# Nine full expert tiles listed from eight chunks, and some of them run between the router's steps of the last chunk

## The edit

A first table (`early_table`) is built in 13 parts during the last aggregation iteration, from the counts of the first eight chunks: it lists nine (`EARLY`) tiles that are already full. SyncE loads their rows when those eight chunks' rows are scattered. Five of these tiles in layer 1 (eight steps of the loop each) and eight in layer 2 (four steps each) run inside the loop body that holds the last chunk's router steps; GpSimd scatters two and seven of them there. `make_table` lists the other 18 (`LATE`) behind. Layer 2's weights and layer 1's tile halves get buffers of their own over `mabs`. Layer 1's shared MLP of the last two chunks moves behind all its tiles, and the first adjacency loads of layer 2 move between tile loads 9 to 14. The running sum over experts takes three wide steps in place of seven narrow ones.

```diff
+SEEN = CH - 2
+EARLY = -(-(2 * SEEN * CW - E * (TILE - 1)) // TILE)
+LATE = TILES - EARLY
+TILE_STEPS = (8, 4)
+BESIDE = (5, 8)
...
     def a_pipeline(eng, iteration):
+
         for k in range(CH):
             iteration(k, True, k >= 1, k >= 2)
-        iteration(CH, False, True, True)
-        iteration(CH + 1, False, False, True)
+        iteration(CH, False, True, False)
...
+    def beside(layer, s):
+
+        i, q = divmod(s, TILE_STEPS[layer])
+        return (layer * TILES + i if 0 <= i < BESIDE[layer] else None), q
+
+    def rows_seen(layer):
+
+        return 16 * 2 * (layer * NB + SEEN * TB)
...
         def load_tile(t):
 
             layer = tile_layer(t)
+            if t % TILES == 0:
+                sp.wait_ge(table_made, 2 * layer + 1)
+                sp.wait_ge(rows_scattered, rows_seen(layer))
+            if t % TILES == EARLY:
+                sp.wait_ge(table_made, 2 * layer + 2)
+                sp.wait_ge(rows_scattered, 16 * 2 * NB * (layer + 1))
...
+        for t in range(WB_BUFS):
+            load_tile(t)
         sp.wait_ge(edges_read, edges_done(CH - 1, CH - 1))
         sp.wait_ge(cols_added, cols_done(CH - 1, CH - 1))
         sp.wait_ge(m_made, CH * NB)
-        for l in range(5):
-            sp.dma_start(ring[:, l, :], adj_in[0, :, l * LB * CW:(l + 1) * LB * CW]).then_inc(ring_landed[l], 16)
...
-        sp.wait_ge(table_made, 1)
-        sp.wait_ge(rows_scattered, 16 * 2 * NB)
-        for t in range(TILES):
+        for t in range(WB_BUFS, TILES):
             load_tile(t)
+            if EARLY <= t < EARLY + 5:
+                l = t - EARLY
+                sp.dma_start(ring[:, l, :], adj_in[0, :, l * LB * CW:(l + 1) * LB * CW]).then_inc(ring_landed[l], 16)
...
+                if k == CH - 1 and s == STEPS - 1:
+                    turn_in(0)
+                if k == CH:
+                    tile_beside(0, s)
...
+        def tile_beside(layer, s):
+
+            t, q = beside(layer, s)
+            if t is None:
+                return
+            if layer == 0:
+                if q % 2 == 0:
+                    tile_up_part(t, q // 2)
+                    if q >= 4:
+                        tile_down_part(t, q // 2 - 2)
+                if q == 7:
+                    turn_in(t + 1)
+                    tile_down_part(t, 2)
+                    tile_down_part(t, 3)
+            else:
+                if q < 2:
+                    tile_up_part(t, q)
+                if q == 2:
+                    turn_in(t + 1)
+                if q >= 2:
+                    tile_down_part(t, q - 2)
...
+        a_pipeline(pe, a_iteration)
+        run_tiles(0)
+        for j in range(CH - 2, CH):
+            for hb in range(HID[0]):
+                shared_up(j, hb)
+                if hb:
+                    shared_down(j, hb - 1)
+            shared_down(j, HID[0] - 1)
...
+        def early_table(layer, part):
+
+
+            after_steps()
+            if part == 0:
+                dve.wait_ge(posn_read, CH * layer + SEEN)
+                table_step(dve.tensor_tensor(ntile[:], base[:], start[:], ALU.subtract))
+            elif part == 1:
+                table_step(dve.tensor_tensor(filled, ntile[:].unsqueeze(2).to_broadcast([P, E, CH - 1]), limit[:, :, 1:],
+                                             ALU.is_ge))
...
+            else:
+                dve.tensor_scalar(table[:, layer, 0, 0:EARLY], tile_row[:, 0:EARLY], float(LAST_ROW), None, ALU.min)
+                dve.tensor_scalar(table[:, layer, 1, 0:EARLY], tile_e[:, 0:EARLY], float(E - 1), None, ALU.min
+                                  ).then_inc(table_made, 1)
...
+        def tile_beside(layer, s):
+
+            t, q = beside(layer, s)
+            if t is not None and q == TILE_STEPS[layer] - 1:
+                tile_low_part(t + 1)
+            t, q = beside(layer, s - TILE_STEPS[layer])
+            if t is not None and q == 1:
+                tile_out(t)
...
+                if k == CH - 1 and 1 <= s <= EARLY_PARTS:
+                    early_table(0, s - 1)
+                if k == CH - 1 and s == STEPS - 1:
+                    tile_low_part(0)
+                if k == CH:
+                    tile_beside(0, s)
+                if k == CH and s == at["place"] + 3:
+                    make_table(0)
...
         a_pipeline(dve, a_iteration)
-        make_table(0)
-        run_tiles(0, TILES)
+        run_tiles(0)
+        for j in range(CH - 2, CH):
+            shared_add(j)
...
+                if k == CH and s in (12, 20):
+                    scatter_tile((s - 12) // 8)
...
+                if isinstance(k, int) and k == CH and s in (6, 10, 15, 18, 22, 30, 34):
+                    scatter_tile(TILES + (6, 10, 15, 18, 22, 30, 34).index(s))
 
         z_pipeline(pool, z_iteration)
-        for t in range(TILES, 2 * TILES):
+        for t in range(TILES + 7, 2 * TILES):
             scatter_tile(t)
```

More of the change, by code:

```diff
@@ L192, in bass_two_layer_gnn_moe_kernel @@
     absum = term
[L193 to L195 removed]
+    passed = aggf[:, 0:LATE * E].rearrange("p (t e) -> p t e", e=E)
+    shifted = aggf[:, CW - LATE * E:].rearrange("p (t e) -> p t e", e=E)
+    over_limit = aggf[:, LATE * E:LATE * E + E * CH].rearrange("p (e c) -> p e c", e=E)
+    passed0 = ffn[:, 0:EARLY * E].rearrange("p (t e) -> p t e", e=E)
+    shifted0 = ffn[:, CW - EARLY * E:].rearrange("p (t e) -> p t e", e=E)
+    filled = ffn[:, EARLY * E:EARLY * E + E * (CH - 1)].rearrange("p (e c) -> p e c", e=E)
     stats0 = term[:, 0:NB * 6].rearrange("p (b s) -> p b s", b=NB)
@@ L247, in bass_two_layer_gnn_moe_kernel @@
     ntile = sb("ntile", [P, E])
-    cum = sb("cum", [P, E])
+    cumw = sb("cumw", [P, 2, 4 + E])
+    taken = sb("taken", [P, E + 1])
+    dtaken = sb("dtaken", [P, E])
+    row0 = sb("row0", [P, 1])
     shift = sb("shift", [P, 2, E])
@@ L422, in tile_part, with tile_halves, shared_halves @@
                  "bias2": (3 * hid * D, D), "bias1": ((3 * hid + 1) * D + hb, 1)}[what]
-        part = wb[:, t % WB_BUFS, at:at + n]
+        part = (wb, wbz)[tile_layer(t)][:, t % WB_BUFS, at:at + n]
         return part if what in ("high", "low") else part.bitcast(F32)
+    def tile_halves(t):
+        return (tile_x[:, 0, :], tile_x[:, 1, :]) if tile_layer(t) == 0 else (xnfh[:], xnfl[:])
+    def shared_halves(j):
+        return (xnf_last[:, 0, :], xnf_last[:, 1, :]) if j == CH - 1 else (xnfh[:], xnfl[:])
+    def beside(layer, s):
[3 more added lines that the diff above has]
+        return 16 * 2 * (layer * NB + SEEN * TB)
     def tile_count(i, last):
@@ L522, in load_tile @@
             wait(sp, yb_made, t - WB_BUFS + 1)
-            sp.dma_start(wb[:, t % WB_BUFS, 0:BLOB[layer]].bitcast(F32),
+            sp.dma_start((wb, wbz)[layer][:, t % WB_BUFS, 0:BLOB[layer]].bitcast(F32),
                          blob_dram[layer][bass.ds(e, 1)].rearrange("o p f -> (o p) f")
@@ L586, in shared_up @@
         def shared_up(j, hb):
+            n = j * HID[0] + hb
             if hb == 0:
                 wait(pe, xnf_split, j + 1)
[L589 to L593, removed]
+            wait(pe, ffn_gelu, n - 1)
+            at, u = slice(hb * P, (hb + 1) * P), ubank[n % 2]
+            high, low = shared_halves(j)
+            pe.matmul(u[:], ws1h[:, at], high, start=True, stop=False)
+            pe.matmul(u[:], ws1h[:, at], low, start=False, stop=False)
+            pe.matmul(u[:], ws1l[:, at], high, start=False, stop=True).then_inc(ffn_up, 1)
         def shared_down(j, hb):
-            n = hb % H_BUFS
-            if hb == 0:
+            n = j * HID[0] + hb
+            if hb == 0 and j < CH - 2:
                 wait(pe, ffn_added, j)
-            wait(pe, ffn_gelu, j * HID[0] + hb + 1)
+            if hb == 0 and j >= CH - 2:
+                wait(pe, yb_made, TILES)
+            wait(pe, ffn_gelu, n + 1)
             for t in range(TB):
-                last = pe.matmul(dbank[0][:, t * P:(t + 1) * P], h[:, n, t * P:(t + 1) * P], ws2[:, hb, :],
+                last = pe.matmul(dbank[j // (CH - 1)][:, t * P:(t + 1) * P], h[:, n % H_BUFS, t * P:(t + 1) * P],
+                                 ws2[:, hb, :],
                                  start=hb == 0 and t == 0, stop=hb == HID[0] - 1, skip_group_check=True)
@@ L757, in tile_down_part, with run_tiles @@
             last.then_inc(tile_down, 1)
[L759 to L763, removed]
+        def tile_beside(layer, s):
[18 more added lines that the diff above has]
+                    tile_down_part(t, q - 2)
+        def run_tiles(layer):
+            last = (layer + 1) * TILES
+            for t in range(layer * TILES + BESIDE[layer], last):
+                hid = HID[layer]
                 for hb in range(hid):
@@ L767, in run_tiles @@
                         tile_down_part(t, hb - 2)
-                if t + 1 < last:
+                if t + 1 < last and t % TILES != EARLY - 1:
                     turn_in(t + 1)
@@ L821, in z_iteration @@
                     count_ranks(k - 1 + CH)
```

(171 more changed lines are left out.)

57 lines of the change are left out of this document (30 added, 27 removed).

## What the kernel has to compute

```python
x = x + gnn0(_layernorm(x), adj, h0, y)          # adj * (y @ y.T), rows scaled by their L1 norm
x = x + ffn0(_layernorm(x))                      # shared MLP (128-512-128) + top-2 of 8 MLPs (128-512-128)
x = x + gnn1(_layernorm(x), adj, weight, bias)   # adj @ x, an edge term, one linear map
x = x + ffn1(_layernorm(x))                      # top-2 of 8 MLPs (128-256-128), weights by softmax

def ffn0(x):
    shared = gelu(x @ W1s + b1s) @ W2s + b2s
    topw, topi = top_k(softmax(x @ Wr), 2); topw /= sum(topw)
    h = gelu(einsum('sd,edf->sef', x, W1p) + b1p)
    priv = einsum('sef,efd->sed', h, W2p) + b2p
    return shared + einsum('sed,se->sd', priv, one_hot_weighted(topi, topw))
```

## The kernel as it stood

| what | us |
|---|---|
| median of 3 runs | 1545.12 (1543.08 to 1550.31) |
| the profiled execution, time | 1542.41 |
| its span | 1540.5 |
| TensorE busy / VectorE / ScalarE / GpSimd | 1347.9 / 946.9 / 649.5 / 544.7 |
| mean granted clock | 0.952 of full |

### Profiler output for the unedited kernel

One profiled execution on the slowest core, in us unless ns is written; L12 is line 12 of the kernel. 1 busy time (PEld: TensorE's weight loads), 2 busy tenths in 40 slices (PEclk: granted clock), 3 DMA queues, 4 the chain that ended last, 5 costly groups with the idle time before them and its releaser, 6 DMA issues.

```text
span 1540.5 us, 21779 instructions
## 1 busy us (share of the span) xinstructions
PE 1347.9 (87%) x6590; PEld 840.0 (55%) x6590; DVE 946.9 (61%) x2669; ACT 649.5 (42%) x1098; POOL 544.7 (35%) x490
## 2 busy tenths in 40 slices
PE   5998999999999999997699995899999999558770
PEld 2343444444444445455588885366666666447660
DVE  6875868686777767674222322877777777533333
ACT  3454444443444444442244442655555554223330
POOL 2102020211202020213155554336546555547772
PEclk9999999999999999997799998899999999879995
DMA  9689899797978797874355552788888888146555
GB/s 305 248 345 342 304 344 343 259 335 262 331 283 327 267 339 265 292 253 173 132 199 189 181 200 93 287 291 312 310 293 308 306 298 265 55 143 189 176 155 205
DMA packets 116594, 392.92 MB, mean 255 GB/s; under 512 B 19733, under 2 KB 45364, under 8 KB 87057
## 3 DMA queue, kind: packets, MB, share of 16 engines
q1 hardware_dynamic: 73408, 330.86, 61.5%
q10 hardware_dynamic: 30256, 37.08, 6.9%
q0 software_dynamic: 12832, 23.81, 4.3%
HBM read 337.38 MB, written 59.51 MB: 258 GB/s over the span
## 4 chain that ended last, share of the span: by engine, by line
PE 52%; issue 11%; DVE 10%; POOL 8%; DMA 4%; ACT 3%; DVEq 0%; POOLq 0%; SPq 0%; ACTq 0%
PE agg L663 14%; PE d L754 6%; PE s L647 5%; PE agg L790 4%; PE d L707 4%; POOL y_scratch L1561 4%; POOL rows_scratch L1552 3%; PE d L602 2%; DMA y_scratch<-yo,ids 2%; DVE adj_over_wb L363 2%; PE d L717 2%; PE u L739 2%; PE agg L795 2%; PE u L741 1%; PE u L740 1%
## 5 line engine op out<-in xcount | busy, mean ns | idle before, releaser
L663 PE MATMUL agg<-m,xn 128*128 128x512 f32 (+1 forms) x800 | 399.2, 585 | 0.0
L1336 DVE TENSOR_TENSOR m<-s,ring 128x512 f32<-128x512 f32 (+1 forms) x400 | 268.2, 675 | 168.0 <-PE s L647 124.9
L957 ACT ACTIVATE mabs<-m 128x512 f32<-128x512 f32 (+1 forms) x400 | 242.9, 618 | 296.6 <-DVE m L1336 281.6
L647 PE MATMUL s<-ymov,ysta 128*128 128x512 f32 (+1 forms) x400 | 251.3, 632 | 30.1 <-DVE m L1336 15.5
L1561 POOL DMA_INDIRECT y_scratch<-yo,ids x216 | 215.3, 997 | 164.9 <-DVE yo L1240 95.5
L1552 POOL DMA_INDIRECT rows_scratch<-xrow,idx x160 | 189.0, 1181 | 177.0 <-DVE idx L1171 92.2
L663 PEld LDWEIGHTS agg<-m,xn 128*128 128x128 f32 x800 | 152.1, 191 | 68.4 <-issue 46.6
L985 ACT ACTIVATE h<-u,wb 128x512 f32<-128x512 f32 x162 | 111.4, 688 | 172.7 <-PE u L741 172.2
L647 PEld LDWEIGHTS s<-ymov,ysta 128*128 128x128 f32 x400 | 75.3, 190 | 173.6 <-issue 95.2
L1538 POOL TENSOR_TENSOR rstd<-vareps,mhalf 128x4 f32<-128x4 f32 x30 | 38.6, 1287 | 367.5 <-DVE vareps L1065 367.5
L363 DVE TENSOR_TENSOR adj_over_wb<-ring,adj_over_wb 128x512 fp32r<-128x512 f32 (+1 forms) x216 | 138.5, 672 | 47.3 <-ACT adj_over_wb L1020 43.5
(11 more groups left out here) (194 smaller groups left out, 1802.0 us busy)
## 6 DMA issues: line engine op xcount, KB each, us to landing
ring<-in_adj_in SPq DMA_DIRECT2D x180, 1024.0 KB, 5.7
ring<-in_adj_out SPq DMA_DIRECT2D x30, 1024.0 KB, 8.6
wb<-blob_scratch SPq DMA_DIRECT2D x27, 834.0 KB, 4.4
rows_scratch<-yo ACTq DMA_DIRECT2D x81, 260.0 KB, 6.5
stage<-in_adj_out SPq DMA_DIRECT2D x19, 1024.0 KB, 8.4
ring<-in_adj_in SPq DMA_DIRECT2D x20, 784.0 KB, 4.8
xt<-rows_scratch SPq DMA_DIRECT2D x54, 260.0 KB, 3.8
wb<-blob_scratch SPq DMA_DIRECT2D x27, 449.0 KB, 4.2
```

Of the source, the lines that this page charges most:

```text
L647: pe.matmul(sbank[s % 2][:, 0:n], ysta[:, s * P:(s + 1) * P], ymov[:, k % 2, 0:n], start=True, stop=True).then_inc(s_made, 1)
L663: pe.matmul(abank[:, 0:n], xn[:, b, :], m[:, b % M_BUFS, 0:n], start=b == 0, stop=b == NB - 1).then_inc(S["agg_blocks"], 1)
L957: act.activation(mabs[:, b % ABS_BUFS, 0:width(k)], m[:, b % M_BUFS, 0:width(k)], ACT.Abs).then_inc(abs_made, 1)
L1336: dve.tensor_tensor(m[:, s % M_BUFS, 0:width(k)], sbank[s % 2][:, 0:width(k)], slot_part(LOAD_AT[k, l, False][0], s % LB, width(k)), ALU.m ...
```

## Measured

Run time went down by 3.6%.

The changed kernel takes 1489.93 us (median of 8, 1486.72 to 1495.93) against 1545.6 for the kernel before (median of 8 as well): ratio 0.9643, 95% interval 0.9622 to 0.9664, some 55 us less. The profiled execution has a span of 1485.1 us, 55.4 under the one before.

What follows compares the result with a forecast made beforehand. The prediction took TensorE's order to bound layer 1 and GpSimd layer 2. Layer 1's 34 us plus layer 2's 18 less 2 for the early tables made 50 us, so 1495 us, range 1476 to 1514.

Steps and rivals of the forecast that it cites:

- What bounds each stage: TensorE's order bounds layer 1, which gains about 34 us; GpSimd bounds layer 2, which gains 18 us.
- The window of layer 1: After aggregation: tile 0 near 705 us, five tiles 36 us, router matmuls 5, waits 4, end near 750.
- The shared MLP at the hand-back: Behind layer 1's tiles: about 16 us for two chunks, hidden by last scatter and load, all but some 4.
- GpSimd in layer 2: Before the first tile scatter: 23 us of idle time goes, less 5 for queueing and tile 9, so 18.
- The early tables: Two early tables, 26 small VectorE steps, cost about 2 us in the busy last chunk of layer 1.
- The strongest way to no gain: Shared in-order queues: 40 steps at 2.1 us eat layer 1's gain, 1545 us; within half a per cent 0.03, slower 0.02.

## Looking back

### Why the prediction was right, and which part did what

The prediction said 1495 us, 50 less than before; measured were 1489.93, 55 less. The main cause of the gain is that each layer's first nine tiles (tiles 0 to 8) no longer wait for the rows of the last two chunks and for the full table; in layer 1 they no longer stand behind the shared MLP either. With the shared MLP moved and the table built earlier, but the first loads still waiting for all rows, the kernel took 1537.32 us (0.9977 of the kernel before). With the loads let go after eight chunks and still no tile between the router's steps it took 1504.14 (0.9753). With the tiles between the steps it takes 1489.93 (0.9643). By the marks of the traces, counted from each layer's end of aggregation (layer 1: 702.06, 703.38, 702.68 and 700.72 us; layer 2: 1326.0, 1320.51, 1300.14 and 1289.53):

| | before | order alone | and early list | and tiles beside (the changed kernel) |
|---|---|---|---|---|
| layer 1, first tile matmul, us | 50.8 | 38.8 | 19.3 | 2.8 |
| layer 1, first add of read-back rows, us | 256.7 | 250.1 | 230.4 | 220.4 |
| layer 2, end of the last tile scatter, us | 190.6 | 190.9 | 178.2 | 171.7 |

So of 55.2 us the order gives 6.3 (6.6 and -0.3), the early list 32.4 (19.7 and 12.7), the running beside 16.5 (10.0 and 6.5); by the ratios of the times it is some 4, 35 and 17. The shares hold for this order of steps. In layer 1 the list and the moved shared MLP need each other: before, the shared MLP's last matmul, ahead of tile 0 in TensorE's order, ended at 739.8 us, 37.7 behind the aggregation, so the list by itself could have started tile 0 some 13 us sooner at most (an estimate from that mark, not run), the order by itself started it 12 sooner, and both together 31.5. How much of the 55 us is TensorE's clock, 0.67 before in the 51 us behind layer 1's aggregation and 1.00 now, was not separated.

- **What bounds each stage: right.** TensorE bounds layer 1's tiles, so that what starts sooner ends sooner; GpSimd's four scatters a tile bound layer 2's. The first read-back add of layer 1 came 36.3 us sooner (forecast 34), the last scatter of layer 2 18.9 sooner (forecast 18).
- **The window of layer 1, in which five tiles run beside the router: forecast 4.6 us too late.** Tile 5 was to start near 750 us and started at 745.4. Five tiles with the router's matmuls and waits took 41.8 us from the first matmul at 703.6, not 45 from 705. TensorE's waits in it were 3.6 us (4 were forecast), 2.8 of them at once, while VectorE built the full table (small steps from 731.7 on, 3.7 us to the table itself, 5.8 to their end) ahead of the next tile's low half.
- **A seam that the sum left out: 4 us.** Between the nine early tiles and the rest the next tile's rows are turned only behind the last down matmul of the ninth. The changed kernel, TensorE and VectorE there in order of time:

```profile
773.60 0.60 PE L771 MATMUL s<-ident,xt 128*128 128x128 f32 x4
...
775.40 0.17 DVE L1409 CAST ids<-xt 128x4 uint32<-128x4 f32 x1 [0.91 <-DMA y_scratch<-yo,ids]
...
776.08 0.68 DVE L1396 TENSOR_TENSOR tile_x<-s,tile_x 128x512 fp32r<-128x512 f32 x1
...
776.82 0.50 PE L783 MATMUL u<-tile_x,wb 128*128 128x512 f32 x1 [2.63 <-DVE tile_x L1396]
...
777.94 0.63 PE L784 MATMUL u<-tile_x,wb 128*128 128x512 f32 x1
```

  The tile's first matmul came 2.9 us late (10.0 behind that of the tile before, where 7.1 is the rule), and the tile ran 1.3 us long at a lower clock. Of the 2.63 us that TensorE waits there 0.9 are VectorE's, which waits for a scatter of an earlier tile's results before it comes to the next tile's low half; in three of the four other kernels with this seam that were run VectorE does not wait so and TensorE waits 1.67, in the fourth VectorE waits 1.60 and TensorE 3.31. The seam cancelled most of what the window gave more, and that is luck: neither the lower clock nor VectorE's wait comes in every kernel that has the seam.
- **The shared MLP at the hand-back: right in kind, 2.7 us in place of 4.** With it left out the first read-back add came 12.03 us behind the last tile's bias add, with it 14.69; the rest of its 14 us (906.2 to 920.3) hides behind the last scatter and the load. Forecast was that all but 4 us would hide.
- **GpSimd in layer 2: right in sum.** Forecast was that its idle time of 23 us before the first tile scatter goes, all but 5; what idled in the changed kernel is 6.7 us, so some 17 went, and the scatters came a little closer (every 1.29 us in place of 1.32). Of the 6.7 us 5.7 lie before tile 9's scatter, since tile 9 waits for the last rows, their load and its matmuls. The last row scatter's record ends at 1352.5, its data landed at 1353.9 and tile 9's rows were turned from 1357.3. That a GpSimd transfer's record ends when its descriptors are written and not when its data has moved is what the Trainium skill says (Perfetto Trace Analysis, DMA Instruction — SWDGE (GPSIMD)); this trace agrees, with 1.4 us between the two.
- **The early tables: no cost seen, where 2 us were taken off.** The aggregation of layer 1 ended at 700.7 us with them in it, 702.1 without, and between 700.7 and 703.4 in all the kernels profiled; a cost of 2 us could not be told in that spread, but nothing points to one. In layer 2 the stretch up to the end of aggregation, which holds the second early table, took 367.0 to 368.4 us in the kernels with it and 367.2 before.
- **Where the credit was misplaced.** The prediction names the early list as what lets tile 0 start, but its sum is told as tiles and scatters filling the router's time. With no tile beside the router 39 of the 55 us were there already: in layer 1 tile 0 followed the router's last matmul without a wait, 19.3 us behind the aggregation, and in layer 2 the first tile scatter followed the last row scatter at once, where 16 us had lain between them. The window of layer 1 was long before because the first load waited for a table that VectorE built after the shared MLP's last add. The chain of waits of the kernel before (start, length, what) shows the shared MLP's last add, SyncE's table read, the weights' load and tile 0:

```profile
739.83 0.69 DVE xres L1392
...
745.08 0.48 SPq L515
...
747.20 5.53 DMA wb<-blob_scratch
752.86 0.76 PE u L739
```

  The last rows' landing is not in this chain; it became the bound at 735 us once the table came earlier, in the kernel with the order alone. The router itself was not long: its chain on TensorE takes 17 to 19 us.
- **The strongest way to no gain did not come.** It was that every step of the shared loop waits for the slowest engine, at 2.1 us a step in layer 1; the 40 steps of the five tiles took 1.05 us each.
- **The size: 50 forecast, 55 measured, in part by luck.** The window gave 4.6 us more than forecast (1.3 of them since the aggregation itself ended sooner, which lies within the spread of the profiles), the early tables 2, the hand-back 1.3 and layer 2 0.9; the seam, which the sum had at nothing, took 4 back.

### What to carry to other kernels

At a hand-over between two stages, ask first which of the next stage's inputs need the last piece of the stage before: a partial list that covers the first few items takes the last piece's scatter, landing, table and load out of the path, and was worth here twice what interleaving the two stages' instructions was (32.4 us against 16.5), once other work in front of the first items (the shared MLP) had been moved. Interleave after that, and count the seam where the partial list ends; to turn and load the first item of the second list ahead of the end of the first might close it, which was not run. Work that nothing waits for (here a shared MLP) belongs where the engine would wait for a round trip through HBM anyway; 11 of its 14 us cost nothing there.

### What the runs showed of the hardware

A single wait of 2.6 to 3.3 us in an otherwise full stretch was followed by TensorE at half clock in some places and not in others. The changed kernel, two stretches behind its wait of 2.63 us before tile 9, and the stretch behind an earlier wait of 2.79 us before tile 4 (busy time by engine; the granted clock is the first figure behind POOL's count):

```profile
777.00:781.40 4.40, 4.40 (x17) 3.56 (x18) 0.00 (x0) 2.06 (x3) 3.49 (x4) 0.61 0.98 402
785.00:792.00 7.00, 6.91 (x50) 6.06 (x49) 1.98 (x5) 3.34 (x5) 2.93 (x3) 1.00 0.67 235
738.20:742.60 4.40, 4.31 (x23) 3.44 (x24) 1.29 (x3) 2.63 (x5) 3.49 (x4) 1.00 0.63 160
```

Behind the wait before tile 9 the granted clock is 0.61 for 4.4 us, near the lower of the two levels (1.2 and 2.4 GHz), where a 512-column matmul's record is 0.63 us long in place of 0.40, and 1.00 again in the second row; before the wait TensorE had been full since 738. Behind the longer wait before tile 4 it stayed at 1.00. In the kernel without the shared MLP behind the tiles the same wait before tile 4, again 2.79 us, was followed by the lower clock:

```profile
738.37:742.80 4.43, 4.43 (x16) 3.62 (x17) 1.27 (x3) 1.92 (x3) 3.52 (x4) 0.63 0.61 148
```

With tiles beside the router in layer 1 only, 2.78 us before tile 4 left the clock at 1.00 and 3.31 us before tile 9 took it to 0.61; waits of 1.67 us before tile 9, in three kernels, all left it at 1.00. That the clock follows how busy TensorE has lately been is what the Trainium skill says (TensorE: Matmul & The Clock Gate, Part 1: The HAM clock gate); the trace agrees in that the clock fell behind a wait, and shows besides that the length of one wait alone does not tell whether it falls. Where it fell before tile 9 of the changed kernel, the wait cost 1.3 us more, about half its length again.
